# Turning h2 by a DMA transpose and feeding x through ScalarE in a state space tower with one feed-forward layer

## The diff under test

The host lays x out with (state, real/imaginary) on the partitions, once in order and once with the two swapped, and ScalarE copies a tile of it into PSUM; four small TensorE transposes and ScalarE's swap go. h2 is cut into halves by ScalarE, turned by a DMA transpose and joined by ScalarE, as h1 already is; the eight TensorE transposes of h2 go. The state space product is written to p_b, which they used. The orders of operations on all engines change as below.

```diff
+        x_in = sb("x_in", [P, 2, 2 * TH * C])
         turn_f, turn_l, turn_k = (sb(n, [P, TH, PW]) for n in ("turn_f", "turn_l", "turn_k"))
         angle, wave = sb("angle", [P, 2, TH, PW]), sb("wave", [P, 2, TH, PW])
         power = sb("power", [P, 2, 2, TH, PW])
...
         h2_lo = sb("h2_lo", [P, 2, NB, P], F32R)
@@ -152,8 +152,8 @@
...
+            def turn_h2(t):
+
+                sp.wait_ge(S["h2cut"], t + 1)
+                sp.sem_inc(S["h2go"], 1)
+                sp.dma_start_transpose(h2_turned[:, :, :], h2_halves).then_inc(S["h2turn"], 16)
...
             def turn(t, par, more):
                 if more:
-                    sp.wait_ge(S["x_t"], t + 1)
-                    load_x(t + 3, 1 - par)
+                    sp.wait_ge(S["x_ps"], t + 2)
+                    load_x(t + 4, par)
+                if not (isinstance(t, int) and t == TILES):
+                    turn_h2(t + 1)
                 if not (isinstance(t, int) and t + 2 > TILES):
                     turn_h1(t + 2)
                 sp.wait_ge(S["fin"], NC * t + NC)
...
-                if nxt:
-                    pe.wait_ge(S["x_sw"], t + 1)
-                    if feed:
-                        pe.wait_ge(S["g_prod"], t)
                 if cur:
                     pe.wait_ge(S["h1hi"], t + 1)
                     pe.wait_ge(S["h1lo"], t + 1)
                     if feed:
-                        pe.wait_ge(S["h2lo"], t)
-                if nxt:
-                    pe.sem_inc(S["x_go"], 1)
-                    for h in range(TH):
-                        pe.transpose(p_x[:, h * C:(h + 1) * C], x_in[:, prv, h, :], ident[0:C, 0:C])
-                        last = pe.transpose(p_x[:, (TH + h) * C:(TH + h + 1) * C], x_swap[:, prv, h, :], ident[0:C, 0:C])
-                    last.then_inc(S["x_t"], 1)
-                if cur:
+                        pe.wait_ge(S["h2_s"], 2 * t)
                     triangle(pe, 0, True, True).then_inc(S["y_mm"], 1)
...
                 if feed:
+                    pe.wait_ge(S["h2hi"], t)
+                    pe.wait_ge(S["h2lo"], t)
                     feed_forward(t, prv, 0, n)
-                if cur:
-                    pe.wait_ge(S["h2_s"], 2 * t + 2)
-                    for k in range(NB):
-                        last = pe.transpose(p_b[:, k * P:(k + 1) * P], h2[:, k * P:(k + 1) * P], ident)
-                    last.then_inc(S["h2T"], 1)
                 if nxt:
                     pe.wait_ge(S["g_split"], t + 1)
                     pe.wait_ge(S["q_split"], t + 1)
                     for h in range(TH):
                         g_of = [g[:, h, :, :].rearrange("p a c -> p (a c)") for g in (g_hi, g_lo)]
-                        last = three(pe, p_a[:, h * 512:(h + 1) * 512], q_hi[:, h, :], q_lo[:, h, :], *g_of, True, True)
+                        last = three(pe, p_b[:, h * 512:(h + 1) * 512], q_hi[:, h, :], q_lo[:, h, :], *g_of, True, True)
                     last.then_inc(S["h1T"], 1)
...
-            def swap(par):
-
-                for r in range(2):
-                    ins = act.activation(x_swap[:, par, :, r::2], x_in[:, par, :, 1 - r::2], ACT.Copy)
-                ins.then_inc(S["x_sw"], 1)
+            def x_to_psum(t, par, turn):
+
+                act.wait_ge(S[f"ld_x{par}"], 16 * (turn + 1))
+                act.activation(x_psum, x_in[:, par, :], ACT.Copy).then_inc(S["x_ps"], 1)
...
-            def take_h1(t):
+            def take_h1(t, bank):
 
                 act.wait_ge(S["h1T"], t + 1)
-                act.activation(by_head(h1_t), by_head_psum, ACT.Copy).then_inc(S["h1_t"], 1)
+                act.activation(by_head(h1_t), by_head_psum(bank), ACT.Copy).then_inc(S["h1_t"], 1)
                 act.wait_ge(S["h1_t"], t + 1)
                 act.activation(h1_hi[:, :, :], h1_t[:, :, :], ACT.Copy).then_inc(S["h1hi"], 1)
-                act.activation(h1_halves[:, :, :], halves_of(h1_t[:, :, :].rearrange("p k c -> p (k c)")), ACT.Copy)\
-                    .then_inc(S["h1cut"], 1)
-
-            take_h1(0)
+
+            def part_h1(t):
+                act.activation(h1_halves[:, :, :], halves_of(flat_t(h1_t)), ACT.Copy).then_inc(S["h1cut"], 1)
...
-                if n is None or n < TILES - 1:
+                if cur:
+                    act.wait_ge(S["h2_s"], 2 * t + 2)
                     if feed:
-                        act.wait_ge(S["x_t"], t)
-                    act.wait_ge(S[f"ld_x{par}"], 16 * (turn + 2))
-                    swap(par)
-                if cur:
-                    act.wait_ge(S["h2T"], t + 1)
-                    act.activation(h2_hi[:, par, :, :].rearrange("p k c -> p (k c)"), p_b[:, :], ACT.Copy).then_inc(S["h2hi"], 1)
+                        act.wait_ge(S["h2lo"], t)
+                    act.activation(h2_halves.rearrange("p (r l) -> p r l", r=2), halves_of(h2[:, :]), ACT.Copy).then_inc(S["h2cut"], 1)
                 if nxt:
-                    take_h1(t + 1)
+                    take_h1(t + 1, p_b)
+                    high_u(t + 1)
+                    part_h1(t + 1)
                 if feed:
                     act.wait_ge(S["hwT"], t)
                     if n is None or n >= 2:
@@ -699,9 +703,18 @@
                     act.activation(hw_hi[:, :], p_x[:, 0:P], ACT.Copy).then_inc(S["hw_split"], 1)
                 if n is None or n < TILES - 1:
                     waves(t + 2)
+                if cur:
+                    act.wait_ge(S["h2turn"], 16 * (t + 1))
+                    act.activation(halves_of(flat_t(h2_t)), h2_turned[:, :, :].rearrange("p (r k) c -> p r (k c)", r=2), ACT.Copy)\
+                        .then_inc(S["h2_t"], 1)
+                    act.wait_ge(S["h2_t"], t + 1)
+                    act.activation(h2_hi[:, par, :, :], h2_t[:, :, :], ACT.Copy).then_inc(S["h2hi"], 1)
+                if n is None or n < TILES - 1:
                     high_q(t + 2)
-                if nxt:
-                    high_u(t + 1)
+                    act.wait_ge(S["g_prod"], t + 1)
+                    if feed:
+                        act.wait_ge(S["hw_split"], 2 * t)
+                    x_to_psum(t + 2, par, turn + 1)
...
+            def make_q(t, par):
+
+                pool.wait_ge(S["u_split"], t)
...
+            def low_u(t):
+
+                pool.wait_ge(S["u_hi_s"], t + 1)
+                pool.tensor_tensor(u_lo, u, u_hi.bitcast(F32), ALU.subtract).then_inc(S["u_split"], 1)
                 own.start()
-                if cur:
-                    pool.wait_ge(S["u_hi_s"], t + 1)
-                    pool.tensor_tensor(u_lo, u, u_hi.bitcast(F32), ALU.subtract).then_inc(S["u_split"], 1)
...
+                if nxt:
+                    make_u(t + 1)
+                    low_u(t + 1)
                 if n is None or n < TILES - 1:
                     make_powers(t + 2, par)
-                    make_q(par)
-                if nxt:
-                    make_u(t + 1)
+                    make_q(t + 2, par)
...
             def products(t, par):
 
-                dve.wait_ge(S["x_t"], t)
+                dve.wait_ge(S["x_ps"], t)
                 dve.wait_ge(S["power_done"], t)
                 for k, g in enumerate((g_a, g_b)):
-                    x = p_x[:, k * TH * C:(k + 1) * TH * C].rearrange("p (h c) -> p h c", h=TH)
+                    x = x_psum[:, k * TH * C:(k + 1) * TH * C].rearrange("p (h c) -> p h c", h=TH)
...
+                if nxt:
+                    low_h1(t + 1)
                 if n is None or n < TILES - 1:
                     phases(t + 2)
-                if cur:
-                    dve.wait_ge(S["h2hi"], t + 1)
-                    dve.tensor_tensor(h2_lo[:, par, :, :].rearrange("p k c -> p (k c)"), p_b[:, :],
-                                      h2_hi[:, par, :, :].rearrange("p k c -> p (k c)").bitcast(F32), sub).then_inc(S["h2lo"], 1)
-                if nxt:
-                    low_h1(t + 1)
                 if feed:
                     dve.wait_ge(S["hw_split"], 2 * t - 1)
                     dve.tensor_tensor(hw_lo[:, :], p_x[:, 0:P], hw_hi[:, :].bitcast(F32), sub).then_inc(S["hw_split"], 1)
+                if cur:
+                    dve.wait_ge(S["h2hi"], t + 1)
+                    dve.tensor_tensor(h2_lo[:, par, :, :], h2_t[:, :, :], h2_hi[:, par, :, :].bitcast(F32), sub)\
+                        .then_inc(S["h2lo"], 1)
+                if feed:
                     for c in range(NC):
                         dve.wait_ge(S["o_mm"], NC * (t - 1) + 1 + c)
                         finish(prv, c).then_inc(S["fin"], 1)
...
+    x = arrays["x"].reshape(C, TILES, TH, N, 2)
+    x = np.stack([x, x[..., ::-1]], 2)
+    arrays["x"] = np.ascontiguousarray(x.transpose(4, 5, 1, 2, 3, 0).reshape(P, TILES, 2, TH, C))
```

More of the change, by code:

```diff
@@ L109, in build @@
         powers = sb("powers", [P, 2 * PW])
-        x_in = sb("x_in", [C, 2, TH, P])
-        x_swap = sb("x_swap", [C, 2, TH, P])
+        x_in = sb("x_in", [P, 2, 2 * TH * C])
```

(56 more changed lines are left out.)

## The computation

```python
h = _L0_tok_ref(...)           # K = 2 * Re(einsum('chn,hnl->chl', Cc, exp(dtA * ell)))  -> (64, 128, 1024)
h = concatenate([cls_tok, h], axis=1)                                                  # -> (64, 129, 1024)
h = h + _L0_attn_ref(_layernorm(h))   # causal convolution with one kernel of 1024 taps, plus D * u
h = h + _L0_ffn_ref(_layernorm(h))
# _L0_ffn_ref:
base_out = einsum('bsd,od->bso', x, W_base) + b_base
weights = sparsemax(einsum('bsd,ed->bse', x, W_router) + b_router)                     # 8 experts
h = einsum('bsd,edr->bser', x, lora_A)                                                 # rank 16
out = base_out + einsum('bser,bse,ero->bso', h, weights, lora_B)
```

## The kernel as it stood

| what | value |
|---|---|
| time, median of three (lowest to highest) | 1599.88 us (1598.55 to 1600.21) |
| the profiled execution: time, span | 1597.78 us, 1595.8 us |
| TensorE (PE) busy, matmuls | 1530.8 us, 96% of the span |
| VectorE (DVE) busy | 1218.7 us, 76% |
| ScalarE (ACT) busy | 694.2 us, 44% |
| GpSimd (POOL) busy | 967.4 us, 61% |
| granted TensorE clock, mean | 0.99 of full speed |
| DMA transpose of h1, issue to landing | 4.3 us (median of 65) |
| chain of waits that ended last | PE 93%, of it the h2 transposes (p_b, L531) 4%, x transposes (L505, L506) 1% and under 1%; DVE 3%, ACT 2% |

### Its profile

The page is one execution under the profiler, slowest core; times in us unless marked ns, Lnnn a source line. Parts: engine busy times, 40 slices in busy tenths (PEclk is TensorE's granted clock), DMA queues, the critical chain, the costliest instruction groups (busy, mean ns, idle before and its releaser), DMA issues.

```text
span 1595.8 us, 27216 instructions
## 1 busy us (share of the span) xinstructions
PE 1530.8 (96%) x9314; PEld 1457.1 (91%) x9314; DVE 1218.7 (76%) x2514; ACT 694.2 (44%) x825; POOL 967.4 (61%) x1209
## 2 busy tenths in 40 slices
PE   2669999999999999999999999999999999999998
PEld 1559999999999999999999999999999999999998
DVE  5767787777778777877787778777877877787774
ACT  2544444444444444434443444444444444443440
POOL 1466666666666666666666666666666666666650
PEclk9979999999999999999999999999999999999999
DMA  4312212221222221122212221222122222112211
GB/s 94 96 31 49 44 43 56 48 47 44 56 43 46 50 56 41 43 56 56 41 43 56 56 41 43 56 50 46 43 56 43 47 50 56 41 43 56 56 40 40
DMA packets 163380, 79.82 MB, mean 50 GB/s; under 512 B 148818, under 2 KB 153307, under 8 KB 163364
## 3 DMA queue, kind: packets, MB, share of 16 engines
q1 hardware_dynamic: 163364, 79.61, 22.7%
HBM read 11.69 MB, written 33.82 MB: 29 GB/s over the span
## 4 chain that ended last, share of the span: by engine, by line
PE 93%; DVE 3%; ACT 2%; DMA 1%; issue 0%; POOL 0%; SPq 0%; DVEq 0%; POOLq 0%
PE p_f L388 19%; PE p_f L389 19%; PE p_f L390 19%; PE p_a L388 9%; PE p_a L389 8%; PE p_a L390 8%; PE p_b L531 4%; PE p_a L409 2%; PE p_x L505 1%; PE p_x L389 1%; PE p_x L388 1%; PE p_x L390 1%; DMA g_b<-in_k_half 1%; PE p_x L506 0%; PE p_x L543 0%
## 5 line engine op out<-in xcount | busy, mean ns | idle before, releaser
L388 PE MATMUL p_f<-wa_hi,h_hi 128*128 128x386 f32 (+1 forms) x1560 | 535.8, 343 | 0.0
L390 PE MATMUL p_f<-wa_hi,h_lo 128*128 128x386 f32 (+1 forms) x1560 | 529.7, 340 | 0.0
L389 PE MATMUL p_f<-wa_lo,h_hi 128*128 128x386 f32 (+1 forms) x1560 | 529.4, 339 | 0.0
L388 PEld LDWEIGHTS p_f<-wa_hi,h_hi 128*128 128x128 f32 x1560 | 293.7, 188 | 4.9
L389 PEld LDWEIGHTS p_f<-wa_lo,h_hi 128*128 128x128 f32 x1560 | 295.0, 189 | 2.8
L390 PEld LDWEIGHTS p_f<-wa_hi,h_lo 128*128 128x128 f32 x1560 | 294.2, 189 | 0.0
L782 POOL TENSOR_TENSOR power<-wave,size 128x128 f32<-128x128 f32 x64 | 68.6, 1073 | 287.0 <-ACT wave L591 287.0
L842 POOL TENSOR_TENSOR h_bias<-h,biases 128x1024 f32<-128x1024 f32 x65 | 155.1, 2386 | 93.1 <-DVE h L1129 93.1
L692 ACT ACTIVATE h_hi<-p_b 128x1024 fp32r<-128x1024 f32 x65 | 66.8, 1027 | 299.6 <-PE p_b L531 299.6
L827 POOL TENSOR_TENSOR g_a<-g_a,g_b 128x1024 f32<-128x1024 f32 x64 | 153.1, 2392 | 62.5 <-DVE g_b L1063 62.5
L1085 DVE SCALAR_TENSOR_TENSOR res<-p_f,rstd,res 128x250 f32<-128x250 f32 x65 | 31.1, 478 | 192.1 <-PE p_f L390 192.1
(11 more groups left out here) (176 smaller groups left out, 3252.0 us busy)
## 6 DMA issues: line engine op xcount, KB each, us to landing
out<-res SPq DMA_DIRECT2D x129, 256.0 KB, 3.1
res<-in_L_ffn_W_base SPq DMA_DIRECT2D x8, 512.0 KB, 3.4
x_in<-in_x SPq DMA_DIRECT2D x64, 64.0 KB, 2.6
h_turned<-h_halves SPq DMA_TRANSPOSE x65, 4.3
biases<-in_L_ffn_lora_A SPq DMA_DIRECT2D x8, 64.0 KB, 3.0
h<-in_L_ffn_lora_B SPq DMA_DIRECT2D x1, 512.0 KB
h_t<-kpad SPq DMA_DIRECT2D x1, 512.0 KB, 4.8
biases<-in_L_ffn_b_base SPq DMA_DIRECT2D x1, 512.0 KB, 3.2
```

What stands on the lines that cost most here:

```text
L388: pe.matmul(o, x_hi, y_hi, start=start, stop=False)
L389: pe.matmul(o, x_hi, y_lo, start=False, stop=False)
L390: return pe.matmul(o, x_lo, y_hi, start=False, stop=stop)
```

## Measured

Run time went up by 5.4%.

The changed kernel takes 1686.58 us (median of 4 runs, 1685.52 to 1688.76) against 1600.05 us of the kernel before in the same rounds: a ratio of 1.0544, 95% interval 1.0526 to 1.0562. It is 86.5 us slower. The forecast was 1605 us with a range of 1568 to 1632 us.

The account below looks back on a forecast made before the run. TensorE was taken to bound the kernel before; afterwards a loop through VectorE and ScalarE, with 3.85 us of new waiting for 3.8 us removed, gives 22.85 us per step. Small additions of 6 us in all led to 1605 us, range 1568 to 1632 us.

Parts of the forecast that it names:

- TensorE's saving: On TensorE, eight h2 transposes (1.1 us per step) and four x transposes (0.3 us) go; alone it would need about 1510 us.
- the loop and the size of its wait: VectorE's phases, ScalarE's waves, join and h2_hi, then VectorE's h2_lo: 3.85 us new waiting per step against 3.8 us removed.
- the DMA transpose of h2 and its cut into halves: Cut (1.9 us) and DMA transpose (4.3 us) of h2 should end before VectorE's phases do and cost nothing.
- VectorE's dense work: VectorE from products to the last finish: step of 22.8 us less waits of 3.0 and 0.8 us, about 19.0 us.
- small additions: low_h1 close behind h1_hi on ScalarE, and two DMA transposes per step perhaps landing late: 0.1 us per step, 6 us in all.
- The way to the other side: Loop shorter than summed, handovers overlapping, VectorE less disturbed: 0.5 us per step, 1568 us; chance of faster 0.36.

## Review

### Why the prediction was right in its loop and wrong in its size

**The main cause.** The kernel is 86.5 us slower because a loop through VectorE now sets the step, and in it VectorE's operations last 106.5 us longer: GpSimd operations that run at the same time hold them up. The loop's one wait, 241.1 us for h2_hi (the high part of h2, which ScalarE makes after the join), only replaces 241.0 us of waiting for TensorE. The rest of VectorE's idle time shrank by 17 us.

Three runs show the parts. With GpSimd's u and u_lo cut short, so that the two VectorE operations beside them are as short as before, the kernel took 1625.75 us: this part of the new hold costs 60.8 us. With GpSimd's g_lo cut to an eighth it took 1569.56 us, 117.0 us less, and VectorE's h2 operations lost 117.4 us: hold on h2 counts in full as well. With ScalarE's order alone changed, so that the join of h2 no longer stands behind waves (and one other copy, high_q, comes later), it took 1558.88 us, 127.7 us less, and the wait for h2_hi lost 135.2 us: VectorE's loop is the limit. No run takes only the added 59.2 us from h2. That they make up the remaining 26 us is worked out: with u and u_lo cut short VectorE was still busy 43.9 us longer than before, and idle 15.4 us less.

**Right: TensorE's saving buys nothing.** The forecast said that removing twelve transposes per step would leave TensorE with slack instead of a time of 1510 us, slack of about 1.4 us per step. TensorE's busy share fell from 96% to 87%; it waits 110.9 us for VectorE's products and 50.9 us for g_lo, 2.5 us per step, more than forecast because the step itself grew. Its share of the chain fell from 93% to 2%.

**Right: the loop and the size of its wait.** The forecast had VectorE finish the phases, ScalarE do waves, the join and h2_hi, and only then VectorE's h2_lo, the three finishes and the next products, 3.85 us of new waiting where 3.8 us of waiting for TensorE fall away. Measured: 241.1 / 65 = 3.7 us of new waiting, where 192.1 + 53.5 = 245.6 us, 3.8 us per step, fell to 4.6 us in all.

**Right, as far as the waits show: the DMA transpose of h2 and its cut into halves cost nothing.** The two transposes per step land in 4.3 us each (median), as the one did before, and ScalarE waited for the turned h2 0.5 us in the whole run. No run leaves out the cut alone.

**Wrong: VectorE's dense work was taken over as 19.0 us per step.** Measured the same way, the step less VectorE's waits for h2_hi and for TensorE, it was 19.2 us before and 20.6 us after. The figure was a remainder, and it contained holds by GpSimd that depend on when VectorE arrives. The change shifts the arrivals in three places. VectorE comes to h2 some 0.8 us earlier against GpSimd's g_lo, since it no longer waits for TensorE ahead of the centring: 152.0 to 211.2 us. GpSimd's u (the difference of two parts of h1), moved up in its order, now falls on the gate: 15.0 to 47.3 us. GpSimd's u_lo (the low part of u) falls on h_lo of h1, which moved up too: 79.0 to 109.8 us. The sum is 122.3 / 65 = 1.9 us per step by groups, 106.5 / 65 = 1.6 us by the engine's busy time; less the 17.1 / 65 = 0.3 us of idle time saved, that leaves 1.4 us. The start times of g_lo's 64 operations give the mean step:

```profile
L837 POOL TENSOR_TENSOR g_lo<-g_a,g_hi x64: 2344/2406/2410, 93.8 to 1539.5; 128x1024 fp32r<-128x1024 f32 x64
```

in the kernel before, and after:

```profile
L851 POOL TENSOR_TENSOR g_lo<-g_a,g_hi x64: 2340/2375/2380, 97.1 to 1631.1; 128x1024 fp32r<-128x1024 f32 x64
```

That is (1539.5 - 93.8) / 63 = 22.95 us and (1631.1 - 97.1) / 63 = 24.35 us, 1.4 us more. (The 22.8 us of the forecast, counted as 57 steps in 1300 us, were slightly low.) The forecast let the step grow by 0.1 us for small additions and had no term for the holds. One of these additions was that VectorE's h_lo of h1 "now follows closely on h1_hi": VectorE waited for h1_hi 2.4 us in the whole run, so nothing came of that as a wait.

**The way to the other side had the same blind spot.** It had "VectorE's operations less disturbed" making the kernel faster by 0.5 us per step. They were disturbed more. That g_lo lengthens h2 could be seen in the trace before: an h2 operation of 512 columns took 1.21 us on average where the centring of as many columns took 0.75 us.

**The x part.** The estimate of 0.3 us per step for the four x transposes, as a part of TensorE's saving, was worth almost nothing in time: with the x part of the change alone, TensorE's busy time fell from 1530.8 to 1499.5 us and the kernel took 1596.81 us against 1598.01 us. The 39.9 us that VectorE no longer waited for TensorE came back as 37.8 us in its h2 operations.

The Trainium skill, page "SBUF — State Buffer", section "Who interferes with whom", says that VectorE and GpSimd share one pair of ports, and that a VectorE instruction with two SBUF inputs contends with a GpSimd instruction that reads SBUF. The same page of the Trainium skill, section "Summary: rules for kernel authors", says that of these two the second to issue is blocked until the first finishes. The traces agree: h2 has both inputs in SBUF and ends 1.2 us after g_lo in both kernels, wherever it started.

### What to carry to other kernels

When work leaves the engine that sets the time, draw the loop through the engines that remain, in their written order, and price it with undisturbed durations plus the overlaps with GpSimd at the new start times; a "dense" remainder from the old trace has the old overlaps in it. A wait that disappears right ahead of a VectorE operation on two SBUF tiles may come back inside that operation as a longer duration, where no view of waits shows it: compare the busy time of engines whose work has not changed. And place a join of data that is long ready ahead of an operation that waits for the end of a chain: here a new order on ScalarE alone (the join moved forward, one copy moved back) turned a kernel 5.4% slower than before into one 2.4% faster.

### What the runs showed of the hardware that was not expected

- The hold on h2 lasts until the GpSimd instruction's end. The two h2 operations ended 1.2 us after g_lo: 804.28 to 805.48 us after, 807.26 to 808.46 us before. That is about what they take when free: with g_lo cut to 128 columns they lasted 1.42 us, 1.27 us of it behind g_lo's end.
- It takes tiny operations too: the gate, 8 columns, lasted 0.23 us free and 0.75 us beside a GpSimd operation that began 0.02 us earlier and lasted 0.74 us. Not every overlap holds: a VectorE addition on 8 columns with both inputs in SBUF (tau, L1090) lasted 0.17 us at 808.41 us, while GpSimd's power operation on 1 column (rstd, L860) ran from 808.27 to 808.82 us. Why this one went free is open.
- It goes the other way as well. GpSimd's u_lo on 16 columns lasted 1.15 us beside h_lo, and GpSimd's q_lo, 256 columns, lasted 0.74 us before and 1.28 us on average after, when it falls on h2_lo.
- VectorE operations with one input in PSUM, and the statistics with one SBUF input, were not held: the centring took 747 ns before and 745 ns after, the statistics 684 and 685 ns, though GpSimd's sum g_a ran beside the one and its h_bias beside the other. The Trainium skill, page "SBUF — State Buffer", section "Who interferes with whom", says that a VectorE instruction with at most one SBUF input, outside its two-port modes, does not contend; these rows agree. The gate has one SBUF tensor and a scalar per row and was held; no run tells whether it ran in such a mode.
